# The order of VectorE's work in the outer part of a four-network graph kernel

### What does this kernel compute?

```python
def _L1_gnn_ref(h, adj, W, a):            # "front" of the outer part
    Wh = h @ W
    e = leaky_relu((Wh @ a1)[:, :, None] + (Wh @ a2)[:, None, :], 0.2)
    attention = softmax(where(adj > 0, e, NEG_INF), axis=2)
    kth = top_k(attention, 16)[0][:, :, -1:]
    attention = where(attention < kth, 0.0, attention)
    return elu(attention @ Wh)
def _L2_gnn_ref(feature, graph, weights, bias):   # "middle"
    out = feature + einsum('bni,doi->bno', feature, weights)
    return out + take(bias, graph, axis=0).sum(axis=2)
def _L3_gnn_ref(x, adj, W, b, attn):      # "back"
    h = x @ W.T + b
    scores = where(adj == 0, -inf, (h @ attn) @ h.T)
    return elu(softmax(scores) @ h)
x = _layernorm(x + _L0_gnn_ref(...))      # inner part, 3 layers
x = _layernorm(x + _L1_gnn_ref(x, adj, ...))
x = _layernorm(x + _L2_gnn_ref(x, adj, ...))
x = _layernorm(x + _L3_gnn_ref(x, adj, ...))
```

### What does the change do?

In DVE's stream of an outer step, the first three parts of the label planes of group i+1 come ahead of the column sums of group i+2 (they came behind both capped sums). The front's capped sum comes ahead of the back's. The statistics of r2 (norm n2) come ahead of the front's scores. No operation is added, taken away or resized, and no other engine's stream is touched.

```diff
                 normed(i, n3, lambda g: pair(mc, g), u3[own], [(u3_turned, 2 * (i - 1))])
+                for part in range(3):
+                    hots(i + 1, part)
                 outer_cols(i + 2)
+                capped(i + 1, ef, fexpd, xs[:, i + 1, :, :] if inside(i + 1) else None, r2, fsum)
                 capped(i - 1, eb, bexpd, u3[1 - own], y[1 - own], bsum,
                        [(out_done[1 - own], ((i - 1) >> 1) * 16)])
-                capped(i + 1, ef, fexpd, xs[:, i + 1, :, :] if inside(i + 1) else None, r2, fsum)
-                for part in range(3):
-                    hots(i + 1, part)
+                outer_moments(i + 1, n2, lambda g: r2[:, g, :], u2_raw)
                 front_scores(i + 2)
-                outer_moments(i + 1, n2, lambda g: r2[:, g, :], u2_raw)
                 hots(i + 1, 3)
                 normed(i + 1, n2, lambda g: r2[:, g, :], r2)
```

### Where does the old version spend its time?

How to read it: one execution, slowest core, us unless ns; L and a number is a source line. 1 busy time by engine, 2 the same in 40 slices (tenths; PEclk the granted TensorE clock), 3 DMA queues, 4 the chain that set the end, 5 groups by cost and what they waited for, 6 DMA issues and landing times.

```text
span 1709.6 us, 34852 instructions
## 1 busy us (share of the span) xinstructions
PE 1619.6 (95%) x10748; PEld 1181.1 (69%) x10748; DVE 1473.5 (86%) x4559; ACT 1271.6 (74%) x2753; POOL 947.2 (55%) x746
## 2 busy tenths in 40 slices
PE   3999999999999999999999999999979999999995
PEld 3677666677676777777777777776657777777773
DVE  4788888988988898889889998999878998989973
ACT  3878888777777877787778888877746777677774
POOL 3366666555545654564457666678463545445442
PEclk9999999999999999999999999999989999999998
DMA  8301100010000000000010000000100011010101
GB/s 288 91 20 38 38 20 12 6 37 0 0 0 0 0 0 0 0 0 0 0 46 27 26 13 26 26 14 25 38 13 1 20 38 38 20 38 20 32 26 37
DMA packets 49751, 45.90 MB, mean 27 GB/s; under 512 B 2432, under 2 KB 48176, under 8 KB 49648
## 3 DMA queue, kind: packets, MB, share of 16 engines
q1 hardware_dynamic: 48384, 41.87, 8.1%
q0 software_dynamic: 400, 1.97, 0.3%
q10 hardware_dynamic: 864, 0.81, 0.2%
HBM read 36.25 MB, written 8.39 MB: 26 GB/s over the span
## 4 chain that ended last, share of the span: by engine, by line
PE 61%; DVE 13%; ACT 12%; issue 6%; POOL 5%; SPq 1%; DVEq 1%; DMA 0%; ACTq 0%; POOLq 0%
PE bank L1027 22%; PE bank L1040 21%; PE bank L1101 3%; PE bank L1137 3%; DVE junk L1366 3%; PE bank L987 3%; PE bank L1015 2%; ACT bank L767 2%; POOL xin L638 2%; PE bank L1091 2%; PE bank L1111 2%; ACT gt L765 2%; DVE z L1410 1%; DVE aw L1512 1%; DVE gt L1429 1%
## 5 line engine op out<-in xcount | busy, mean ns | idle before, releaser
L1040 PE MATMUL bank<-w2h,gt 128*128 (+1 forms) x3072 | 565.3, 273 | 1.6 <-DVE z L1439 1.6
L1027 PE MATMUL bank<-ht,w1h 128*128 128x512 f16 x1536 | 458.0, 380 | 9.9 <-DVE gt L1429 8.9
L765 ACT ACTIVATE gt<-bank,b1c 128x512 f16<-128x512 f32 x384 | 263.8, 687 | 216.9 <-PE bank L1027 215.8
L1040 PE MATMUL bank<-w2l,gt 128*128 (+1 forms) x1536 | 418.7, 273 | 0.0
L1040 PEld LDWEIGHTS bank<-w2h,gt 128*128 128x128 f16 x3072 | 301.0, 98 | 56.3 <-issue 2.1
L1429 DVE TENSOR_TENSOR gt<-bank,gt 128x512 f16<-128x512 f32 x384 | 259.3, 685 | 86.6 <-ACT bank L767 86.3
L1027 PE MATMUL bank<-ht,w1l 128*128 128x512 f16 x768 | 291.3, 379 | 0.0
L479 POOL TENSOR_TENSOR rstd<-ve,half 128x4 f32<-128x4 f32 x96 | 100.7, 1049 | 306.8 <-DVE ve L1400 240.5
L767 ACT ACTIVATE bank<-bank,b1c 128x512 f32<-128x512 f32 x384 | 253.4, 660 | 0.0
L1027 PEld LDWEIGHTS bank<-ht,w1h 128*128 (+1 forms) x1536 | 147.0, 98 | 120.3 <-issue 15.1
L1040 PEld LDWEIGHTS bank<-w2l,gt 128*128 128x128 f16 x1536 | 150.3, 98 | 42.8
(11 more groups left out here) (202 smaller groups left out, 3387.5 us busy)
## 6 DMA issues: line engine op xcount, KB each, us to landing
xs<-in_x SPq DMA_DIRECT2D x16, 512.0 KB, 4.8
xin<-in_x SPq DMA_DIRECT2D x16, 512.0 KB, 3.9
out<-xin SPq DMA_DIRECT2D x16, 512.0 KB, 3.2
adji<-in_adj SPq DMA_DIRECT2D x28, 256.0 KB, 3.7
xin<-in_L_gnn_W SPq DMA_DIRECT2D x8, 512.0 KB, 4.1
gt<-in_L_gnn_W SPq DMA_DIRECT2D x2, 1024.0 KB, 11.0
z<-in_adj SPq DMA_DIRECT2D x4, 256.0 KB, 10.3
aw<-in_L_gnn_attn_w ACTq DMA_DIRECT2D x1, 512.0 KB, 7.8
```

Of the source, the lines that this page charges most:

```text
L765: eng.activation(gt[:, 0, m, :], hid[HID[m]][:, :], ACT.Gelu, scale=1.0 / WS, bias=b1c[:, l, m:m + 1]).then_inc(gh_done, 1)
L1027: ins = eng.matmul(hid[HID[m]][:, :], w[:, l, k, m * 128:(m + 1) * 128], ht[own][:, a, k, :], start=(n == 0), stop=(n == 3 * KD - 1))
L1040: ins = eng.matmul(pair(ff, g), gt[:, a, k, g * N:(g + 1) * N], w[:, l, k, :], start=(k == 0 and a == 0 and w is w2h and g % 2 == 0), stop ...
```

### How long did it take before?

| | before |
|---|---|
| median of 3 runs | 1712.25 us (1711.98 to 1712.99) |
| profiled execution: its time, and its span | 1711.39 us, 1709.6 us |
| PE (TensorE matmul) busy | 1619.6 us (95%) |
| DVE busy | 1473.5 us (86%) |
| ACT busy | 1271.6 us (74%) |
| POOL busy | 947.2 us (55%) |
| 1452 to 1504 us, two outer steps: PE, DVE, ACT, POOL busy | 50.04, 48.34, 38.08, 26.00 of 52.00 us |
| granted TensorE clock in that stretch | 1.00 of full speed |

### What happened to the run time?

Change in run time: +1.0%.

The changed kernel took 1730.95 us (median of 4 runs, 1728.21 to 1731.48) against 1712.46 us for the kernel before (median of 4 runs): a ratio of 1.0101, 95% interval 1.0089 to 1.0114, so slower by 1.0%, clear of the noise. Its profiled execution took 1731.19 us with a span of 1729.4 us. Busy time hardly moved on three engines: PE 1622.0 us (94%), DVE 1470.1 (85%), ACT 1273.8 (74%). POOL's rose by 25.5 us to 972.7 (56%).

A forecast was written before the change was run, and what follows sets the result against it. PE, nearly full in the outer steps, was taken to be held by the loop from `mid` over DVE's column sums to `spread_across`: 13 x 1.5 = 19.5 us, less about 1 us, +18.5 us, so 1730.8 us, range 1722 to 1738.

The forecast's parts named there:

- The loop, and that it does not wear off: PE's `mid` starts DVE's leg to the column sums, which `spread_across` needs; PE's wait of about 1.9 us returns each step.
- The price of a step, 1.5 us: Outer step: 2.5 us of planes against 0.6 us slack before `spread_across`, about 1.9 us wait, less 0.4 us saved.
- The relief before the norm of r2: Before r2's turns: POOL's addition falls from 3.64 to 2.35 us, norm some 0.6 us sooner, PE's 0.4 us wait goes.
- The count of steps and the total: Steps 1 to 13 cost 1.5 us each, 19.5 us; step 14 may return about 1 us; sum +18.5 us, 1730.8 us.
- That the swaps only shift work into idle time: DVE's stream: the two other swaps, besides the planes' move, only shift work into DVE's idle time.
- The other side, 1706.6 us: DVE runs far enough ahead of PE; only r2's wait falls, 14 x 0.4 = 5.6 us; faster given 0.06.

### Why was the prediction right?

**The main cause.** The change made the kernel slower because it put 2.4 us of label planes on VectorE between the norm of u3 and the column sums, which TensorE needs for `spread_across`, its first matmuls of the next scores. TensorE then idled 1.58 us in each steady step before it could start them. With the planes moved alone the kernel took 1730.07 us and TensorE idled the same 1.58 us. The whole change with only the column sums taken out from behind the planes took 1710.73 us, with no such wait.

**The loop, and that it does not wear off: right.** The prediction said that TensorE's `mid` (its matmuls of the middle network) starts VectorE's leg (statistics, norm of u3, planes, sums), that the sums release TensorE, and that TensorE's queue then leads to the next `mid`, so the wait comes back in every step. The chain of waits after the change has just these members: VectorE waits 0.73 us for the second half of `mid`, TensorE waits for the sums, and eleven intervals from `mid` to `mid` are 28.00 us each where they were 26.75. With 0.8 us of planes fewer ahead of the sums, and none beside GpSimd's additions, the wait fell to 0.77 us and the step to 27.19 us: once the slack is used up, each microsecond on the leg is a microsecond of the step.

**The price of a step, 1.5 us: somewhat too high.** It was 1.9 us of new wait less 0.4 us of the old wait before the turn of r2. Measured from start to start of TensorE's matmuls, `spread_across` followed the turn of u3 after 0.88 us before (1466.94 to 1467.82) and after 2.62 us with the change (1476.18 to 1478.80): 1.74 us more. The turn of r2 followed `count` after 1.44 us before and 0.98 us after: 0.46 us less. The two make 1.28 us, against 1.25 us measured from `mid` to `mid`. The 1.9 us were too high because the slack was read at the start of a weight load (1467.71), while the matmul behind it started at 1467.82. The idle times of the rows are no better guide: for the same wait the weight-load row has 1.82 us and the matmul row 1.58 us, and the ends of matmuls, from which the 1.58 us run, are modelled.

**The relief before the norm of r2: the 0.4 us went, but not for the reason given.** The prediction had GpSimd's addition fall from 3.64 to 2.35 us, the norm of r2 come 0.6 us sooner, and so TensorE's wait for it vanish. The addition came down only to 3.25 us, because the swap of the two capped sums put the back's sum (1.22 us, two inputs from SBUF) beside it. And the norm came no sooner: it started 23.89 us after the start of `mid` before (1454.34 to 1478.23) and 24.00 us after it with the change (1463.58 to 1487.58). Even with the planes moved alone, where the addition took 2.36 us, it started at 24.09 us, since the column sums and capped sums ahead of it were late by the planes. TensorE's old wait vanished because TensorE itself, held before `spread_across`, came to the turn of r2 later than the norm. That this was worth the 0.4 us of the sum is luck.

**The count of steps and the total: the total is right by balance.** The prediction took 13 steps at 1.5 us, 19.5 us, gave 1 us back in the step that has planes but no sums, and so came to +18.5 us; the medians differ by 18.5 us. In the profiled executions, which differ by 19.8 us, the same 13 steps made 14.4 us (0.2, eleven times 1.25, and 0.5), and the step without sums gave back 0.2 us. The rest came from places on which the prediction did not count. 2.8 us arose up to the start of the second `mid`, a stretch in which VectorE still ran the last norms of the inner part; there TensorE waited 3.62 us for the first column sums instead of 1.20. And 2.7 us arose behind the last `mid`. The 8 matmuls of the last queries took 3.70 us before and 5.20 us after: the granted clock of TensorE was 1.00 while they ran before (1678.6 to 1682.2 us) and 0.70 after (1695.6 to 1700.8 us), with 0.50, the lower of its two levels, in their first 2.4 us. The last 12 matmuls took longer too, at a granted clock of 0.70 before and 0.50 after in the 10 us around them. TensorE's idle times ahead of the last queries were the same in both kernels (0.69 and 1.98 us), so why the clock was lower is open, and so is whether the change has to do with it: over the runs of the kernel before alone, the mean clock of an execution lay between 0.984 and 0.993. None of the 1.25 us per step comes from it, since the granted clock was 1.00 over all steady steps of both.

**That the swaps only shift work into idle time: right for this order.** With and without them, planes ahead, a step takes 28.00 us. With the planes back in the old place they were not harmless: that kernel took 1774.77 us. The swap made VectorE wait 0.72 us for the front's exponentials, the planes started 0.27 us instead of 1.08 us ahead of GpSimd's addition, and the twelve planes took 6.83 us instead of 2.51.

**The other side, 1706.6 us.** It asked for VectorE far enough ahead of TensorE, and for the 0.4 us of each of 14 steps. VectorE cannot get ahead by itself, since its leg starts with TensorE's `mid`; the sums had to be given an earlier place on that leg. With that, TensorE's wait for the norm of r2 was gone, but half of it came back before the next `mid`, where TensorE waited 0.5 us instead of 0.3 for ScalarE. The step was 26.57 us, 0.18 us less than before, and the time 0.9991 of the kernel before (0.9981 to 1.0000).

### What carries over to other kernels?

When two engines hand work to each other in a ring, find on the consumer's row the moment at which each result is wanted, and work out the slack of every result between the producer's start signal and that moment: 2.4 us moved ahead of a result with less than 1 us of slack costs the rest in every turn of the ring. Measure slack and wait from start to start on one row, matmul against matmul. When a wait disappears, look whether its cause came sooner or the waiting engine came later: only the first is a gain. And look at what an operation runs beside before moving either: here VectorE's small bf16 planes and GpSimd's additions held each other up, and whether the planes started 1.08 us or 0.27 us ahead of the addition decided between +1.3 us on GpSimd and +4.3 us on VectorE.

### What did the runs show of the hardware?

VectorE's `tensor_scalar` from SBUF to SBUF in bf16 and GpSimd's two-input additions do not run side by side. With the planes 1.08 us ahead, GpSimd's addition took 3.64 us instead of 2.35: 1.3 us more, about the 1.4 us of planes that were left when it started. With the planes 0.17 to 0.28 us ahead, in three kernels, single planes of 0.2 us lasted 2.44 to 2.47 us and blocks of 4, 8 and 12 planes took 5.24, 6.02 and 6.83 us. A capped sum of 1.22 us with two inputs in SBUF drew the addition out from 2.36 to 3.25 us. The Trainium skill, "SBUF — State Buffer", section "Who interferes with whom", says that VectorE in its two-port modes, or with two SBUF inputs against a GpSimd read, and GpSimd lock each other out for a whole instruction, and that the order of issue decides who waits. The 2.44 us of one plane beside an addition of 2.43 us agree with that. The 3.64 us show more: the addition was kept out by a whole row of planes of 0.2 us each, not by one of them. For the additions the turn lay between 0.29 us of lead, where planes were still held, and 0.46 us, where in one step eight planes ran undisturbed and the addition took 3.45 us. The lead alone does not decide it for every operation of GpSimd: in the changed kernel the planes started only 0.10 us ahead of its multiplication of 128x4 elements, yet they took their usual 2.50 us and kept it out for the whole row, 2.79 us instead of 0.37. What makes the difference was not found.
